# Attention and routing with a rewritten order of tiles, and a centred Wo for the last tile

## The chip, the cores and the metric

One Trainium2 chip, one program on its 8 cores. Two cores share one of the four sequences; each works out the whole attention of its sequence and half of the columns of the output. The metric is the device time in microseconds of the slowest core.

## What is computed

One block of a transformer, with 512 tokens of width 128 per sequence, float32 throughout (`ca`, `sa`, `ga`, `cb`, `sb`, `gb` are rows of a modulation worked out from a conditioning vector):

```
h = layernorm(x) * (1 + ca) + sa
x = x + ga * (attention(h) @ Wo.T)      # 16 heads of 8, rotary, causal
h = layernorm(x) * (1 + cb) + sb
aff = softmax(h @ gate_w.T)             # 8 experts
for each expert e: the 128 tokens with the largest aff[:, e]
    y = (silu(x_in @ w_gate[e].T) * (x_in @ w_up[e].T)) @ w_down[e].T
    out[tokens] += aff * y
x = x + gb * out
```

## The kernel before, in words

**Stages.** Until about 14 us the inputs come in and k, q and their rotated forms are made. Then attention runs in 11 units (`UNITS`): unit 0 and 1 are tile 1 (128 query tokens) with two head sets each, unit 2 is tile 0 with all four, units 3 to 6 are tile 2 and 7 to 10 tile 3, with one head set each. A unit goes through these steps, each on its engine: `first_scores` (TensorE, 658 and 662: scores and causal mask of four row groups i into four PSUM banks), `take_maxima` (VectorE, 1149: four reductions), `turn_maxima` (TensorE, 712), `place_maxima` (VectorE, 1158: the negated maximum goes into q), `second_scores` (TensorE, 677), `exponentiate` (ScalarE, 494, four), `mask_unit` (GpSimd, 356: zeroes above the diagonal of the diagonal tile) and `weigh` (TensorE, 736: probabilities by v). `copy_out` (ScalarE, 502) takes the result out.

**The tail by groups.** Group 0 is tiles 0 and 1, group 1 is tile 2, group 2 is tile 3 (`GROUPS`). A group goes through `heads` (768), `norm_output` (1166, 1168), `normed` (773), `copy_normed` (508), `project` (778, by the gated Wo), `add_residual` (1175), `centre` (1182 to 1189: mean, variance, the centred tile), `centred` (783, a transposition), `copy_turned` (515), `route` (788), `take_logits` (1198, 1203), `soften` (522) and `take_affinity` (1208, 1210); GpSimd makes the reciprocal root in `invert` (362). Beside it the normalised tile is split into three bf16 parts (ScalarE 530 and 536, GpSimd 371, 378, 384).

**Expert 0's ranks.** `spread` (801) turns the affinity of tiles 0 to 2 into rows, three `compare` operations (1263) and six `count` matmuls (814) rank them among each other. When the last tile's affinity is there, `finish_first_ranks` (822) turns it too, four more `compare` (1263) of 128 columns each and four `count` matmuls add it, then `rank` (1290) and `onehot` (1294) follow.

**Experts.** `gather` (953, 961, 970; for expert 0 with `turn_parts`, 931, in it), `gate` (981), `count` (814), `spread_affinity` (for experts 0 and 1 four transpositions, 917; from 2 on one matmul from `aff_rows`, 923), `up` (993), the next `gather`, `scatter` of the expert before (1023), `down` (1007). `turn_halves` (908) stands between the first `gather` and the first `gate`, and `up(0)` waits for ScalarE's copy of it.

**What sets the order.** Each engine's list is written out by hand, and each runs its list strictly in order. Eight PSUM banks go round: the table `BANKS` lists every use in the order in which banks are granted, and a use waits until the one before it in the same bank has been read (`when_free`). `DUMMIES` are short bf16 matmuls of 256 columns (793) that read a constant, placed at `warm` steps; five of 512 columns (`warm_up(WARM_UP[2])`, 617) stand before the last count. SyncE's list of the 16 transfers of expert weights (320 KB each way: two halves per expert) waits for `masked` (unit e) ahead of the first half and for the read of `turn` e + 2 ahead of the second.

Of the kernel before, what the change touches and what calls it, by code (L numbers as in the profile page):

```python
# [15 lines left out]
BF16 = mybir.dt.bfloat16  # L16
# [14 lines left out]
PARTS = 3  # L31
# [21 lines left out]
DUMMIES = (5, 2, 2, 2, 3, 2, 5)  # L53
# [72 lines left out]
def build(nc, x, small, wmod, attn_w, expert_w, rope, bits, out):  # L126
    with ExitStack() as ctx:
# [28 lines left out]
        ones_b = sb("ones_b", [128, 1], BF16)  # L156
        minus_half = sb("minus_half", [128, T])
# [6 lines left out]
        wo_gated = sb("wo_gated", [128, D])  # L164
# [21 lines left out]
        x2_centred = sb("x2_centred", [128, T, D])  # L186
        x2_turned = sb("x2_turned", [128, T, 128])
# [51 lines left out]
        masked = sem("masked")  # L239
# [70 lines left out]
        def _(pool):  # L310
# [7 lines left out]
            pool.memset(ones_b[:, :], 1.0).then_inc(consts, 1)  # L318
            pool.memset(later[:, :], 1.0).then_inc(consts, 1)
            pool.memset(own_parts[:, :], 1.0).then_inc(own_steps, 1)  # L320
            pool.wait_ge(consts, 3)
# [37 lines left out]

            def invert(g):  # L360
# [26 lines left out]
            for u in range(N_UNITS):  # L387
                mask_unit(u)
                if u == 1:
                    pool.wait_ge(gate_steps, 3)  # L390
                    pool.wait_ge(in_vo, 16)
                    pool.tensor_tensor(wo_gated[:, :], gates[:, 0:D], attn_sb[:, 5, :], ALU.mult).then_inc(wo_ready, 1)
                    when_read(pool, "late", 0)
                    pool.tensor_scalar(gate_scaled[:, :], gate_sb, modulate[:, 1, 1:2], None, ALU.mult).then_inc(scaled_ready, 1)
                if u == 7:
                    invert(0)
                if u == 8:
                    normalise(0)
                if u == 9:
                    first_rest(0)  # L400
            second_rest(0)
            invert(1)
            normalise(1)
            first_rest(1)
            invert(2)
            normalise(2)
            first_rest(2)
            second_rest(1)
# [28 lines left out]
        def _(act):  # L437
# [105 lines left out]
            exponentials(1)  # L543
            exponentials(2)
            copy_out(0)
            copy_out(1)
            exponentials(3)
            copy_out(2)
            exponentials(4)
            exponentials(5)  # L550
            exponentials(6)
            copy_out(3)
            exponentials(7, 0, 1)
            copy_normed(0)
            exponentials(7, 1, 4)
            copy_out(4)
            exponentials(8)
            exponentials(9)
            first_part(0)
            exponentials(10, 0, 3)  # L560
            copy_turned(0)
            exponentials(10, 3, 4)
            copy_normed(1)
            soften(0)
            copy_out(5)
            second_part(0)
            copy_out(6)
            copy_turned(1)
            first_part(1)
            copy_normed(2)  # L570
            soften(1)
            second_part(1)
            copy_turned(2)
            first_part(2)
# [22 lines left out]
            act.wait_ge(halves_turned, 1)  # L597
            act.copy(x2_halves[:, :], bank[:, 4, 0:S // 2]).then_inc(halves_ready, 1)
            act.wait_ge(parts_turned, 1)
            act.copy(aff_rows[:, :], bank[0:E * PARTS, 7, 0:S // 2].bitcast(BF16)).then_inc(aff_rows_ready, 1)  # L600
            for e in range(E):
# [6 lines left out]
                if e + 1 < E:  # L608
                    take_gathered(e + 1)
# [3 lines left out]
        def _(pe):  # L613
# [103 lines left out]
            def weigh(w, units):  # L717
# [7 lines left out]
                for u in units:  # L725
# [3 lines left out]
                    for kt in range(t + 1):  # L729
                        if kt == t:  # L730
                            pe.wait_ge(masked, u + 1)
# [684 lines left out]
```

## Time and profile before

| | us |
|---|---|
| median of 3 runs | 117.33 (117.31 to 126.88) |
| the profiled execution | 117.47 |
| its span on the slowest core (core 7) | 115.7 |
| spans of the eight cores | 113.2 to 115.7 |
| TensorE busy on core 7 | 102.4 (89%) |
| VectorE, ScalarE, GpSimd busy | 78.1, 53.6, 33.9 |

The profile is one execution. The span goes from the first to the last instruction of a core; the execution's own time has 1.8 us more around it. A line number is one of the program printed above. In a timeline row the columns are start, duration, engine, line, operation, what is written and read with shapes, a count where equal instructions are merged, and in brackets the idle time before with what ended it. A float32 matmul has two records.

### The profile page before, as it was taken

How to read it: one execution, taken by the hardware profiler on the slowest of the kernel's cores; microseconds unless marked ns; L12 is line 12 of the kernel's file. 1: busy time of each engine (PE TensorE's matmuls, PEld its weight loads, DVE VectorE, ACT ScalarE, POOL GpSimd, SP SyncE). 2: the span in 40 equal slices, each digit the busy share in tenths (PEclk: the TensorE clock that was granted, in tenths of full speed). 3: DMA queues.
4: the chain of work that ended last, by engine and by line, in shares of the span. 5: the costliest groups of instructions: out<-in, count | busy, mean ns of one | idle time of the engine just before them, and what ended most of it. 6: DMA issues, size and time to landing. Idle time of an engine off the chain costs nothing.

```text
span 115.7 us, 4461 instructions; the slowest of 8 cores (113.2 to 115.7 us)
## 1 busy us (share of the span) xinstructions
PE 102.4 (89%) x1816; PEld 81.9 (71%) x1816; DVE 78.1 (67%) x273; ACT 53.6 (46%) x124; POOL 33.9 (29%) x86
## 2 busy tenths in 40 slices
PE   0379998999999999799979886799999999999980
PEld 0347787878775886467758553389899899999960
DVE  4945569998497647188710658787987887978331
ACT  4541748436700885082868443664332532334410
POOL 6140391043560222202281346500303213033110
PEclk9999999999999999999999999999999999999999
DMA  2872000004613988946600000000000000000001
GB/s 65 269 168 88 0 6 3 6 6 121 177 47 119 188 201 207 296 145 157 184 10 0 6 0 0 0 6 0 3 6 0 0 0 6 0 6 0 3 6 45
DMA packets 3764, 7.37 MB, mean 64 GB/s; under 512 B 544, under 2 KB 1056, under 8 KB 3744
## 3 DMA queue, kind: packets, MB, share of 16 engines
q1 hardware_dynamic: 3600, 7.07, 22.6%
q8 instruction: 15, 0.25, 0.8%
q14 instruction: 5, 0.04, 0.2%
q10 hardware_dynamic: 144, 0.01, 0.1%
HBM read 6.95 MB, written 0.13 MB: 61 GB/s over the span
## 4 chain that ended last, share of the span: by engine, by line
PE 76%; DVE 13%; issue 5%; ACT 2%; POOL 1%; DVEq 0%; ACTq 0%
PE bank L677 10%; PE bank L658 9%; PE bank L736 8%; PE bank L993 7%; PE bank L981 6%; PE bank L647 5%; PE bank L712 4%; PE bank L953 4%; PE bank L1007 3%; PE bank L1023 3%; PE bank L662 2%; DVE maxima L1149 2%; PE bank L814 2%; PE bank L923 2%; DVE v_sb L1062 2%
## 5 line engine op out<-in xcount | busy, mean ns | idle before, releaser
L1149 DVE TENSOR_REDUCE maxima<-bank 128x1 f32<-128x384 f32 (+3 forms) x44 | 25.4, 634 | 10.3 <-PE bank L662 10.3
L494 ACT ACTIVATE probs<-bank 128x512 f32<-128x512 f32 (+1 forms) x44 | 21.3, 565 | 16.1 <-PE bank L677 16.1
L356 POOL TENSOR_SCALAR_AFFINE_SELECT probs<-probs 128x512 f32<-128x512 f32 x16 | 10.0, 643 | 29.4 <-ACT probs L494 29.4
L658 PE MATMUL bank<-k_kinds,q_sets 32*128 32x256 f32 (+3 forms) x128 | 14.2, 461 | 0.8 <-issue 0.8
L1304 DVE SCALAR_TENSOR_TENSOR beats<-bank,affinity,later 128x512 bf16<-128x512 f32 (+3 forms) x28 | 13.7, 544 | 0.0
L677 PE MATMUL bank<-q_sets,k_kinds 32*128 32x128 f32 x320 | 13.5, 284 | 0.0
L677 PEld LDWEIGHTS bank<-q_sets,k_kinds 32*128 32x128 f32 x320 | 11.5, 186 | 1.1 <-issue 1.0
L736 PE MATMUL bank<-probs,v_sb 128*32 128x128 f32 x320 | 11.4, 276 | 0.8 <-issue 0.8
L588 ACT ACTIVATE x_exp<-bank,modulate 128x128 f32<-128x128 f32 x8 | 3.7, 459 | 13.5 <-PE bank L953 13.5
L736 PEld LDWEIGHTS bank<-probs,v_sb 128*32 128x32 f32 x320 | 8.3, 109 | 2.1 <-POOL probs L356 1.1
L428 POOL CAST y_parts<-y 128x64 bf16<-128x64 f32 x7 | 1.7, 236 | 26.8 <-DVE y L1349 26.8
L981 PE MATMUL bank<-x_exp,weights 128*128 128x128 f32 x64 | 9.2, 286 | 0.0
L993 PE MATMUL bank<-x_exp,weights 128*128 128x128 f32 x64 | 9.1, 286 | 0.0
L658 PEld LDWEIGHTS bank<-k_kinds,q_sets 32*128 32x128 f32 x128 | 6.1, 184 | 4.0 <-issue 3.0
L1340 DVE TENSOR_TENSOR inner<-bank,silu 128x512 f32<-128x512 f32 (+1 forms) x9 | 5.7, 632 | 4.5 <-PE bank L993 4.5
L993 PEld LDWEIGHTS bank<-x_exp,weights 128*128 128x128 f32 x64 | 7.8, 191 | 1.4 <-issue 1.4
L981 PEld LDWEIGHTS bank<-x_exp,weights 128*128 128x128 f32 x64 | 7.7, 191 | 0.5
L607 ACT ACTIVATE silu<-bank 128x512 f32<-128x512 f32 (+1 forms) x9 | 5.0, 550 | 6.6 <-PE bank L981 6.5
L662 PEld LDWEIGHTS bank<-bits_sb 32*128 32x128 bf16 x256 | 5.2, 92 | 3.3 <-issue 2.4
L953 PE MATMUL bank<-onehot,xn_parts 128*128 128x128 bf16 x96 | 6.7, 219 | 0.0
L647 PE MATMUL bank<-h_t,attn_sb 128*128 128x256 f32 x16 | 6.1, 567 | 0.2 <-ACT h_t L447 0.2
L953 PEld LDWEIGHTS bank<-onehot,xn_parts 128*128 128x128 bf16 x96 | 6.0, 98 | 0.3 <-issue 0.2
(153 smaller groups left out, 174.7 us busy)
## 6 DMA issues: line engine op xcount, KB each, us to landing
weights<-in_expert_w SPq DMA_DIRECT2D x16, 320.0 KB, 4.6
rope_sb<-in_rope SPq DMA_DIRECT2D x2, 256.0 KB, 5.4
x_sb<-in_x SPq DMA_DIRECT2D x1, 256.0 KB, 3.2
attn_sb<-in_attn_w SPq DMA_DIRECT2D x1, 256.0 KB, 3.2
wmod_sb<-in_wmod SPq DMA_DIRECT2D x1, 256.0 KB, 6.1
wmod_sb<-in_wmod SPq DMA_DIRECT2D x1, 128.0 KB, 3.2
attn_sb<-in_attn_w SPq DMA_DIRECT2D x1, 128.0 KB, 5.8
out_x<-result SPq DMA_DIRECT2D x1, 128.0 KB, 1.7
```

Of the source, the lines that this page charges most:

```text
L356: last = pool.affine_select(out=w, in_=w, compare_op=ALU.is_ge, fill=0.0, base=0, pattern=[[0, RT], [1, 128]], channel_multiplier=-1)
L494: act.activation(probs[:, u % 4, i, 0:width(u)], bank[:, bank_of("exp", u, i), 0:width(u)], ACT.Exp, scale=SCALE).then_inc(free[bank_of("e ...
L647: pe.matmul(bank[:, bank_of(name, half), 0:S // 2], attn_sb[:, m, :], h_t[:, columns], start=True, stop=True).then_inc(full[bank_of(name, ...
L658: last = pe.matmul(at[:, n, :], q_sets[rt, j, t * 128:(t + 1) * 128], k_kinds[rt, j // 2, 0:128 * (t + 1)], start=(n == 0), stop=False)
L662: last = pe.matmul(at[:, slot, 128 * t + 32 * c:128 * (t + 1)], shifted[rt, 96 - 32 * c:224 - 32 * c], causal[rt, 0:128 - 32 * c], start=F ...
L677: last = pe.matmul(at[:, slot, kt * 128:(kt + 1) * 128], k_kinds[rt, j // 2, kt * 128:(kt + 1) * 128], q_sets[rt, j, t * 128:(t + 1) * 128 ...
L736: last = pe.matmul(bank[rows(i), k, column:column + 128], v_sb[:, kt, SETS * i + j, :], probs[:, u % 4, i, at:at + 128], start=(u == WEIGH ...
L953: last = pe.matmul(bank[:, 2, 0:SLOTS], xn_parts[:, t, n, :], onehot[:, e % 2, t, :], start=(t == 0 and n == 0), stop=(t == T - 1 and n == ...
L981: last = pe.matmul(tiles_of(to)[:, k, :], weights[:, e, k * 128:(k + 1) * 128], x_exp[:, e % 2, :], start=True, stop=True)
L993: last = pe.matmul(tiles_of(to)[:, k, :], weights[:, e, INNER + k * 128:INNER + (k + 1) * 128], x_exp[:, e % 2, :], start=True, stop=True)
L1149: dve.tensor_reduce(maxima[:, u % 2, first:first + 120 * (len(sets) - 1) + 1:120], score_bank("max", u, i), AX.X, ALU.max).then_inc(free[b ...
L1304: last = dve.scalar_tensor_tensor(out=beats[:, e % 2, t, 0:width], in0=bank[:, 0, t * 128:S], scalar=affinity[:, t, e:e + 1], in1=later[:, ...
```

## The change

Four things are changed.

1. **Orders and banks.** The lists of TensorE, VectorE, ScalarE and GpSimd and the table `BANKS` are new. Among others `turn_maxima(3)` and `turn_maxima(4)` come earlier, `first_scores(7)` comes after `weigh(2)`, `weigh(8)`, `turn_maxima(10)`, `centred(0)` and `normed(1)` come ahead of `second_scores(10)`, and VectorE treats group 1 (`add_residual(1)`, `variance(1)`, `centre(1)`) ahead of `take_logits(0)`. The `warm` steps have 19 dummies in six places instead of 21 in seven.
2. **The last tile.** GpSimd's gated Wo is followed by ScalarE's `centre_weights` (its row means and the centred copy), so `project(2)` is one matmul of 256 columns that gives the projection and the centred projection. VectorE prepares `x_last`, the last tile of x less its mean, early on. The centred tile is then one addition; variance, reciprocal root and x2 itself are worked out beside.
3. **The last tile's comparison.** The affinity of tile 3 is compared as a scalar per row with the spread row of tiles 0 to 2 in one operation of 384 columns, and with its own spread tile in one of 128. What it beats is subtracted in the count by a column of minus ones. The last unit's mask is made per row group.
4. **Moves at the first expert.** `turn_parts` and `turn_halves` are issued after `gather(1)` instead of ahead of `gate(0)` and are copied later; `up(0)` waits for neither. The spread of expert 2 is four transpositions instead of one matmul.

The diff, cut to its core:

```diff
-DUMMIES = (5, 2, 2, 2, 3, 2, 5)
+DUMMIES = (2, 2, 3, 5, 2, 5)
 (POOL)
+            def mask_last(i):
+                t, u = T - 1, N_UNITS - 1
+                when_read(pool, "exp", u, i)
+                w = probs[:, u % 4, i, 128 * t:128 * (t + 1)]
+                pool.affine_select(out=w, in_=w, compare_op=ALU.is_ge, fill=0.0, base=0,
+                                   pattern=[[1, 128]], channel_multiplier=-1).then_inc(masked_last, 1)
+            mask_unit(0)
+            gate_weights()
+            mask_unit(1) ... mask_unit(6)
+            scale_gate()
+            mask_unit(7)
+            invert(0)
+            mask_unit(8)
+            mask_unit(9)
+            normalise(0)
+            mask_last(0) ... mask_last(3)
 (ACT)
+            def centre_weights():
+                act.wait_ge(wo_ready, 1)
+                act.activation(wo_scratch[:, :], wo_gated[:, 0:D], ACT.Copy, scale=-1.0 / D,
+                               accum_out=wo_mean[:, :]).then_inc(wo_ready, 1)
+                act.wait_ge(wo_ready, 2)
+                act.activation(wo_gated[:, D:2 * D], wo_gated[:, 0:D], ACT.Identity, bias=wo_mean[:, :],
+                               scale=1.0).then_inc(wo_ready, 1)
 (PE, project of group 2)
+                        last = pe.matmul(bank[:, k, 0:2 * D], o_t[:, T - 1, :], wo_gated[:, :], start=True, stop=True)
 (PE, order, new)
+            first_scores(3) second_scores(1) finish("gates", 0) turn_maxima(2) first_scores(4)
+            turn_maxima(3) weigh(0, (0,)) second_scores(2) first_scores(5) finish("shift", 0)
+            turn_maxima(4) weigh(1, (1,)) first_scores(6) second_scores(3) weigh(2, (2,))
+            first_scores(7) second_scores(4) turn_maxima(5) finish("heads", 0) turn_maxima(6)
+            second_scores(5) finish("normed", 0) first_scores(8) weigh(3, (3,)) second_scores(6)
+            turn_maxima(7) weigh(3, (4,)) first_scores(9) second_scores(7) weigh(4, (5,))
+            finish("project", 0) turn_maxima(8) first_scores(10) weigh(4, (6,)) second_scores(8)
+            turn_maxima(9) weigh(5, (7,)) finish("heads", 1) second_scores(9) weigh(5, (8,))
+            turn_maxima(10) finish("centred", 0) finish("normed", 1) second_scores(10)
+            finish: project 1, warm 0; weigh(6, (9,)); finish route 0; weigh(6, (10,));
+            finish: centred 1, heads 2, normed 2, route 1, project 2, warm 1, centred 2, route 2,
+                    spread 0, warm 2, warm 3, warm 4, warm 5, count 0, self 0
+            warm_up(WARM_UP[2], bank_of("warm", 5))
+            when_read(pe, "spread", 0)
+            for j in range(T - 1):
+                pe.matmul(at[:, j:j + 1], beats[:, 0, T - 2, (j + 1) * 128:(j + 2) * 128], minus_b[:, :], ...)
+            when_read(pe, "self", 0)
+            pe.matmul(at[:, T - 1:T], beats[:, 0, T - 1, 0:128], ones_b[:, :], ...)
 (PE, experts)
-            turn_halves()          # ahead of gate(0)
-                if e == 0:
-                    turn_parts()   # inside gather(0)
+                if e == 0:         # after gather(1), ahead of down(0)
+                    turn_parts()
+                    turn_halves()
-                if e < 2:
+                if e < 3:          # spread_affinity: four transpositions
 (DVE)
+            dve.tensor_scalar(x_last[:, :], x_sb[:, T - 1, :], moments[:, 0, T - 1, 0:1], None, ALU.subtract)
+            add_residual(1)
+            variance(1)
+            centre(1)
+            take_logits(0)
+            norm_output(2)
+            take_affinity(0)
+            take_logits(1)
+            centre_last()          # x2_centred = bank[:, k, D:2 * D] + x_last
+            variance_last()        # bn_stats, bn_aggr, add EPS of that
+            take_affinity(1)
+            take_logits(2)
             three compare operations of tiles 0 to 2
+            take_affinity(2)
+            add_last()
+            fixed_early[:, 0:T - 1] = after - beaten_early
+            dve.scalar_tensor_tensor(out=beats[:, 0, T - 2, 128:512], in0=bank[:, bank_of("spread", 0), 0:384],
+                                     scalar=affinity[:, T - 1, 0:1], in1=later[:, 128:512], op0=ALU.is_ge, ...)
+            dve.scalar_tensor_tensor(out=beats[:, 0, T - 1, 0:128], in0=bank[:, bank_of("self", 0), 0:128],
+                                     scalar=affinity[:, T - 1, 0:1], in1=later[:, 0:128], op0=ALU.is_le, ...)
+            fixed_early[:, T - 1:T] = after + beaten - beaten (one operation of one column)
```

## Rows read from the trace of the kernel before

**Rows 1.** Span of the slowest core, with its mean granted clock.
```profile
core 7: 115.7 us, clock 0.998
```

**Rows 2.** Busy time of core 7 by stage: TensorE, weight load, VectorE, ScalarE, GpSimd.
```profile
14.00:63.10 49.10, 47.07 (x1157) 35.91 (x1156) 32.39 (x74) 27.64 (x66) 15.70 (x26) 1.00 0.42 110
63.10:75.40 12.30, 9.73 (x94) 6.04 (x95) 8.22 (x45) 5.75 (x22) 6.03 (x15) 1.00 0.00 1
75.40:110.10 34.70, 34.64 (x513) 31.91 (x514) 27.34 (x123) 13.58 (x27) 7.43 (x27) 1.00 0.01 2
```

**Rows 3.** Timeline of core 7, TensorE: first_scores(7), second_scores(3), first_scores(10).
```profile
34.17 1.93 PE L658 MATMUL bank<-k_kinds,q_sets 32*128 32x512 f32 x7
...
36.37 0.39 PE L677 MATMUL bank<-q_sets,k_kinds 32*128 32x128 f32 x3
...
51.28 1.14 PE L658 MATMUL bank<-k_kinds,q_sets 32*128 32x512 f32 x8
```

**Rows 4.** Timeline of core 7, VectorE, ScalarE and GpSimd in attention.
```profile
31.32 2.39 POOL L356 TENSOR_SCALAR_AFFINE_SELECT probs<-probs 128x512 f32<-128x512 f32 x4 [1.35 <-ACT probs L494]
...
52.61 2.48 DVE L1149 TENSOR_REDUCE maxima<-bank 128x1 f32<-128x512 f32 x4 [0.98 <-PE bank L662]
...
57.07 2.07 ACT L494 ACTIVATE probs<-bank 128x512 f32<-128x512 f32 x4 [0.39 <-PE bank L677]
```

**Rows 5.** TensorE's waits for nothing the profile shows, core 7.
```profile
47.51 0.70 PE L658 MATMUL bank<-k_kinds,q_sets 32*128 32x512 f32 x3 [0.79 <-issue]
...
58.62 0.49 PE L736 MATMUL bank<-probs,v_sb 128*32 128x128 f32 x9 [0.79 <-issue]
```

**Rows 6.** The same on core 0, and the page's row on one queue.
```profile
52.45 0.63 PE L736 MATMUL bank<-probs,v_sb 128*32 128x128 f32 x13 [0.56 <-issue]
...
q8 instruction: 15, 0.25, 0.8%
```

**Rows 7.** Timeline of core 7, last tile: heads, centring, reciprocal root, logits, affinity.
```profile
65.98 0.41 PE L768 MATMUL bank<-ident,o_raw 128*128 128x128 f32 x2 [0.15 <-ACT o_raw L502]
...
68.94 0.28 DVE L1175 TENSOR_TENSOR x<-bank,x_sb 128x128 f32<-128x128 f32 x1
...
70.03 0.56 POOL L362 TENSOR_TENSOR rstd<-var,minus_half 128x1 f32<-128x1 f32 x1 [2.00 <-DVE var L1187]
...
71.44 0.23 DVE L1198 SCALAR_TENSOR_TENSOR logits<-bank,rstd,logit_shift 128x8 f32<-128x8 f32 x1
...
72.52 0.17 DVE L1210 TENSOR_TENSOR affinity<-soft 128x8 f32<-128x8 f32 x1
```

**Rows 8.** Timeline of core 7: comparison, warm-up, spread and gather.
```profile
70.06 0.61 DVE L1263 SCALAR_TENSOR_TENSOR beats<-bank,affinity,later 128x384 bf16<-128x384 f32 x1
...
72.90 1.24 PE L617 MATMUL bank<-ident_b 128*128 128x512 bf16 x5
...
74.75 0.62 PE L917 MATMUL bank<-ident,affinity 128*128 128x128 f32 x4
...
75.39 0.83 PE L953 MATMUL bank<-onehot,xn_parts 128*128 128x128 bf16 x12
```

**Rows 9.** Timeline of core 7, first expert.
```profile
76.25 0.46 ACT L588 ACTIVATE x_exp<-bank,modulate 128x128 f32<-128x128 f32 x1 [1.97 <-PE bank L953]
...
76.81 0.42 PE L908 MATMUL bank<-ident,x_own 128*128 128x128 f32 x2
...
77.06 1.06 PE L981 MATMUL bank<-x_exp,weights 128*128 128x128 f32 x8
...
78.28 0.38 PE L923 MATMUL bank<-aff_rows,own_parts 24*128 24x512 bf16 x1
...
82.49 0.40 PE L814 MATMUL bank<-ones_b,beats 128*128 128x1 bf16 x10
```

**Rows 10.** Core 1: TensorE, granted clock and DMA by stretch; its five wide dummies.
```profile
68.00:72.00 4.00, 3.35 (x20) 0.71 0.00 0
...
71.04 2.28 PE L617 MATMUL bank<-ident_b 128*128 128x512 bf16 x5
```

More of the change, by code:

```diff
@@ L543, in _ @@
             exponentials(1)
+            copy_out(0)
             exponentials(2)
-            copy_out(0)
+            centre_weights()
             copy_out(1)
-            exponentials(3)
+            exponentials(3, 0, 3)
             copy_out(2)
+            exponentials(3, 3, 4)
             exponentials(4)
-            exponentials(5)
-            exponentials(6)
+            exponentials(5, 0, 2)
+            copy_normed(0)
+            exponentials(5, 2, 4)
+            exponentials(6, 0, 3)
             copy_out(3)
-            exponentials(7, 0, 1)
-            copy_normed(0)
-            exponentials(7, 1, 4)
+            exponentials(6, 3, 4)
+            exponentials(7)
             copy_out(4)
@@ L558, in _ @@
             exponentials(9)
+            copy_turned(0)
+            copy_normed(1)
+            exponentials(10)
+            copy_out(5)
             first_part(0)
[L560 to L566, printed above, removed]
             copy_out(6)
             copy_turned(1)
+            soften(0)
+            copy_normed(2)
             first_part(1)
-            copy_normed(2)
             soften(1)
+            copy_turned(2)
+            second_part(0)
+            first_part(2)
             second_part(1)
-            copy_turned(2)
-            first_part(2)
             soften(2)
@@ L801, in finish @@
                         last = pe.transpose(tiles_of(k)[:, t, :], affinity[:, t, 0:1].to_broadcast([128, 128]), ident[:, :])
+                elif name == "self":
+                    pe.wait_ge(aff_ready, 3)
+                    last = pe.transpose(bank[:, k, 0:128], affinity[:, T - 1, 0:1].to_broadcast([128, 128]), ident[:, :])
                 elif name == "count":
-                    pe.wait_ge(consts, 4)
+                    pe.wait_ge(consts, 5)
                     pe.wait_ge(beats_early, 1)
                     for j in range(T - 1):
-                        count_tile(bank[:, k, j:j + 1], 0, j)
+                        for i in range(j + 1):
+                            pe.matmul(bank[:, k, j:j + 1], beats[:, 0, i, (j - i) * 128:(j - i + 1) * 128], ones_b[:, :],
+                                      start=(j == 0), stop=False)
                 if name != "count":
@@ L841, in _ @@
             second_scores(1)
+            finish("gates", 0)
             turn_maxima(2)
             first_scores(4)
+            turn_maxima(3)
+            weigh(0, (0,))
             second_scores(2)
+            first_scores(5)
             finish("shift", 0)
-            weigh(0, (0,))
-            first_scores(5)
+            turn_maxima(4)
+            weigh(1, (1,))
             first_scores(6)
-            weigh(1, (1,))
-            turn_maxima(3)
-            turn_maxima(4)
-            turn_maxima(5)
-            first_scores(7)
             second_scores(3)
             weigh(2, (2,))
+            first_scores(7)
             second_scores(4)
+            turn_maxima(5)
+            finish("heads", 0)
             turn_maxima(6)
-            finish("heads", 0)
             second_scores(5)
+            finish("normed", 0)
             first_scores(8)
@@ L866, in _ @@
             second_scores(7)
-            finish("normed", 0)
+            weigh(4, (5,))
+            finish("project", 0)
             turn_maxima(8)
-            weigh(4, (5,))
             first_scores(10)
@@ L907, in turn_halves @@
                 for column in range(T // 2):
[L908 removed]
+                    last = pe.transpose(bank[:, 7, 256 + column * 128:256 + (column + 1) * 128], x2_own[:, column, :], ident[:, :])
                 last.then_inc(halves_turned, 1)
@@ L1273, in _ @@
             last.then_inc(beats_early, 1)
[L1274 removed]
+            take_affinity(2)
+            add_last()
             dve.wait_ge(beats_early, 1)
[L1276 to L1277 removed]
+            dve.tensor_tensor(fixed_early[:, 0:T - 1], after[:, 0:T - 1], beaten_early[:, 0:T - 1],
+                              ALU.subtract).then_inc(rank_steps, 1)
             dve.wait_ge(in_bits, 16)
             dve.wait_ge(aff_ready, 3)
[L1281 to L1284 removed]
+            dve.scalar_tensor_tensor(out=beats[:, 0, T - 2, 128:512], in0=bank[:, bank_of("spread", 0), 0:384],
+                                     scalar=affinity[:, T - 1, 0:1], in1=later[:, 128:512], op0=ALU.is_ge, op1=ALU.mult,
+                                     accum_out=beaten[:, 0, 0:1]).then_inc(free[bank_of("spread", 0)], 1)
+            when_full(dve, "self", 0)
+            dve.scalar_tensor_tensor(out=beats[:, 0, T - 1, 0:128], in0=bank[:, bank_of("self", 0), 0:128],
+                                     scalar=affinity[:, T - 1, 0:1], in1=later[:, 0:128], op0=ALU.is_le, op1=ALU.mult,
+                                     accum_out=beaten[:, 0, T - 1:T]).then_inc(free[bank_of("self", 0)], 1)
+            when_read(dve, "spread", 0)
+            when_read(dve, "self", 0)
+            dve.scalar_tensor_tensor(out=fixed_early[:, T - 1:T], in0=after[:, T - 1:T], scalar=beaten[:, 0, 0:1],
+                                     in1=beaten[:, 0, T - 1:T], op0=ALU.add, op1=ALU.subtract).then_inc(beats_ready, 1)
+            dve.wait_ge(beats_ready, 1)
             dve.wait_ge(rank_steps, 1)
[L1286 to L1288 removed]
             when_full(dve, "count", 0)
[L1290 removed]
+            dve.tensor_tensor(rank[:, 0, :], bank[:, bank_of("count", 0), 0:T], fixed_early[:, :],
                               ALU.add).then_inc(free[bank_of("count", 0)], 1)
```

210 lines of the change are left out of this document (114 added, 96 removed), and 26 rows, old and new, of the table BANKS.

## The prediction

> **What bounds the kernel now.** First the spans by core: core 7 is the slowest, at full clock [rows 1]. Then the busy time by stage [rows 2]: from 14 to 63.1 us TensorE is busy 47.1 of 49.1 us, VectorE 32.4 and ScalarE 27.6; from 63.1 to 75.4 it is busy 9.7 of 12.3 us, part of it dummies, and no engine is full; from 75.4 to 110.1 it is busy 34.6 of 34.7 us. So there are three regimes: attention, where TensorE is the bound and a gain can come only from its waits; the tail of the last tile, a chain of short steps on all engines; the experts, where each TensorE step lengthens the kernel one for one. "Busy" hides short waits, since matmuls that wait behind each other merge in a row. The timeline shows them.
>
> **Attention.** The largest wait with a cause in the program is first_scores(7): its first seven matmuls take 1.93 us and second_scores(3) begins 2.20 us after the start (36.37 less 34.17), while the equal first_scores(10) takes 1.14 for eight and 1.2 until the next step (34.17 and 51.28 in [rows 3]). Three turn_maxima stand straight ahead of it, and its banks wait for VectorE, which has unit 6's reductions and three place_maxima to do. That is 1.0 us. second_scores(4) waits too, behind ScalarE, for less than half of that.
>
> For the new order I walked the engines' lists on paper from 14.0 us, each step beginning when its engine is free, its inputs are there, and the bank's use before it has been read. Durations are those of before: four reductions 2.48 us, four exponentials 2.07, the four masks of unit 2 2.39 [rows 4]; on TensorE first_scores 1.2 us at tile 3 [rows 3] and 0.9 at tile 2, second_scores 1.1 and 0.85, weigh 1.0 and 0.8, a turn 0.35. Results, as end of the same set of steps, before and new, with the unexplained waits (below) taken out of before:
> - through turn_maxima(2): 26.9 and 26.9. The first half doesn't change: what the new order of VectorE gives (unit 1's reductions in one piece) it takes by 0.3 at second_scores(0).
> - through second_scores(5): 41.35 and 40.35. first_scores(7) and second_scores(4) no longer wait. New waits: weigh(2) 0.3 for the mask of unit 2 (GpSimd's 2.39 us end at 35.0, TensorE is there at 34.75).
> - through second_scores(7) and normed(0): 48.5 and 47.4, with a new wait of 0.5 at first_scores(8), whose fourth bank is turn 6's and is read only after norm_output(0) and a reduction.
> - through the last weigh, (6, (10,)): 62.7 and 61.3. No step waits after first_scores(8). 0.4 of this is dummies: 5 ahead of the last weigh become 2, and the weigh no longer stands behind the mask.
>
> That is 1.4 us. A walk leaves out what each of some forty hand-overs adds, so I take 1.1, and 0.4 to 1.8 as its ends. The added operations here cost nothing by the walk: x_last (one VectorE operation, 0.3) lies under the first projections, where VectorE waits 2.0 us; centre_weights (two ScalarE operations, 0.3 and 0.4) ends at 33.3, and copy_out(1) after it at 33.6, ahead of second_scores(3) at 33.9. If that cover is gone it costs 0.3.
>
> **Two waits that no edit touches.** On core 7 TensorE stands still at 46.7 and at 57.8, 0.79 us each with "issue" as its reason, about 1.7 and 1.05 us with the slowing around them [rows 5]. Other cores show the same halts at the same places of the list, or one between the two [rows 6]: second_scores and weigh are complete there, no semaphore is awaited. The three places are 123 and 120 matmuls apart, 240 to 250 recorded instructions, and the instruction queue q8 moved 15 packets with 0.25 MB, some 17 KB each [rows 6]. I read this as fetches of instructions that come late while expert weights fill the DMA queues (share 0.42 over this stage, [rows 2]). The new list has as many instructions, and SyncE issues the same sixteen transfers, the last two about 2 us earlier. So I leave both halts in the sum: 0. As bounds, they vanish (-2.7) or one more comes (+1.0). The Trainium skill, Runtime: NRT & Kernel Launch, section Instruction fetch mechanics, says that the sequencer fetches the next page by its own DMA queue while the present one runs and that the cost is mostly hidden; this trace differs, with 0.79 us twice. By that rule the halts belong to something in the order and may go with it: that is a rival below.
>
> **The tail, to the last affinity.** I count from the end of the last weigh, W (65.44 before). The copy, heads (65.98), norm, normed and the copy of that stay as they are, to W + 2.4 [rows 7]. Then project(2): before it ends at W + 2.9, but its addition runs at 68.94, W + 3.5, since VectorE's list has the group before in front. New, group 1 is through earlier, the matmul of 256 columns adds 0.1 to 0.2, and the centred addition runs at W + 3.05. Before, logits come 2.50 us after the addition (71.44 less 68.94), by statistics 0.3, aggregate 0.2, variance and centring 0.3, and then transposition, copy and route 1.5. New, transposition, copy and route end at W + 4.5, and beside them statistics, variance and GpSimd's root end later: 0.8 of VectorE, then 0.56 [rows 7] give W + 4.65. Logits start at W + 4.7 instead of 6.0: 1.3 gained. Part is given back. The three comparisons of tiles 0 to 2 (0.61, 0.48 and 0.34 us, in all 1.3, the first in [rows 8]) lay in the shadow of that transposition; now they stand between take_logits(2) and take_affinity(2), where ScalarE's exponential needs only 0.45. So logits to affinity, 1.25 before (71.44 to 72.69), becomes 2.0. The affinity is there at T = W + 6.7 instead of 7.25: 0.55 gained. If all of the comparisons were hidden it would be 1.3, and if the copies of ScalarE come in the way (it has four between copy_normed(2) and soften(2)) it would be 0.2.
>
> **From the affinity to gather(0).** Before 2.70 us (72.69 to 75.39, [rows 7, 8]): transposition, four comparisons 1.2, count 0.3, fixed and rank 0.3, one-hot. New on VectorE: add_last 0.2, fixed_early 0.15, 384 columns 0.6 with its read, 128 columns 0.35, one column 0.15: T + 1.5. On TensorE the five wide dummies take 1.24 us [rows 8] from T + 0.25, so the four last counts run at T + 1.5 to 1.7, and rank at T + 1.8 instead of 2.1. spread(1), 0.62 [rows 8], and gather follow at T + 2.45: 0.25 gained, 0 to 0.5 as bounds. The 15 narrow dummies ahead of count(0) end at W + 6.6 and cost 0.05. The tail gains 0.75 in all.
>
> **The first expert.** turn_halves (0.3) and turn_parts (0.3) leave the place ahead of gate(0). x_exp starts 76.25, takes 0.46, and gate(0) starts at 77.06 behind turn_halves [rows 9]; it could start at 76.8. That is -0.3. But both steps are issued again after gather(1), where TensorE has no free time: +0.6. spread(2) becomes four transpositions, 0.62 [rows 8] instead of 0.32 to 0.38 [rows 9]: +0.25. count(2) at 82.49 before waited for VectorE's comparisons, about 0.1 after TensorE was free, which now covers that much: -0.1. Sum +0.45, rounded to +0.5; the two added waits of scatter(0) find their copies done and cost nothing. From then on TensorE is full [rows 2], so it is carried to the end. Its ends: 0 and +0.8.
>
> **Sum.** -1.1 - 0.75 + 0.5 = -1.35 against the profiled execution of 117.47, so 116.1; that execution is 0.14 over the median, so 116.0 against the median of 117.33.
>
> **Rivals.**
> (A) The halts go with the order. For it: they are of different length on different cores, and the weights come some 2 us earlier, so the second may find the queues empty. Against: the same places on all cores, a fixed number of instructions apart. The slowest core would lose 1.5 to 2.7 us more: about 113.9.
> (B) The order gives nothing. The new banks are granted as tightly as the old, first_scores(8) and weigh(2) wait longer than the walk says, and only the tail is gained, against the +0.5 of the first expert. For it: waits of 0.1 to 0.2 are everywhere in the old order too. 117.1.
> (C) TensorE's clock. On core 1 the granted clock fell to its lower level, 1.2 GHz, after the busy attention, mean 0.71 from 68 to 72 us, and the five wide dummies took 2.28 us instead of 1.24 [rows 8, 10]; cores at full clock did the same list. The new list has 2 dummies instead of 7 between heads(2) and spread. If the fall comes right behind W on all cores and lasts into gate(0), the wide dummies cost 1.04 more, four steps of the chain 0.15 each, and spread(1), gather(0) and gate(0), together 2.5 us [rows 8, 9], the same again: +4.1, so 120.1. It decides once the low clock lasts past gather(0); if it ends before, as on core 1, it costs 0.5 to 1.2. Against it: the wide dummies still stand there, and core 7 held its clock. The Trainium skill, TensorE: Matmul & The Clock Gate, section HAM oscillation, says that a kernel with repeated waits of TensorE between its bursts is throttled again each time; core 1's 0.71 agrees, core 7's 1.00 does not.
> (D) The tail's gain is cancelled: the affinity waits for ScalarE. It is inside my range (116.8).
>
> **How the numbers follow.** My forecast 116.0 has 0.6, A 0.18, B and D 0.16, C 0.06. The forecast's own ends, adding the bounds as if half of them came together, are 114.9 and 117.0; the range takes in most of A and B: 114.0 to 117.6. A measurement can tell about 2% from no change, 2.35 us, so the line to faster is at 114.98. A is faster, and 0.08 of my own case: 0.26. Slower, over 119.7, is C with part of it left out: 0.04. The rest, 0.70, lies within 2%.
>
> **What would show it.** Right: first_scores(7) in 1.2 us; weigh(2) with a short wait for GpSimd and first_scores(8) with one for VectorE; the last weigh 1 to 1.5 us earlier counted from first_scores(0), halts aside; logits of tile 3 at W + 4.7 with the root as releaser, affinity at W + 6.7; gather(0) at W + 9.2; and from gather(0) to count(2), 7.1 us before, 7.6. Wrong: waits on ScalarE or VectorE at units 3 to 6; the halts gone, or a third; a granted clock below 1 between the last weigh and gate(0) on core 7; TensorE idle between up(0) and gate(1), so that the moved steps cost nothing.

## The result

The changed kernel took 117.81 us in the median of 10 runs, the kernel before 117.23 in the median of 10 beside it: ratio 1.0062, 95% interval 1.0038 to 1.0087. It is slower by 0.6%, where 116.0 and a gain of 1.1% were forecast, and it lies 0.2 us above the range. The ratio leaves out one slow execution of each kernel (126.88 and 128.95 us; in the latter two cores had a mean granted clock of 0.82).

Spans of the cores in the profiled execution, 117.79 us:

```profile
core 1: 115.8 us, clock 0.971
core 2: 115.2 us, clock 0.985
core 3: 115.2 us, clock 0.970
core 4: 115.0 us, clock 0.970
...
core 6: 112.4 us, clock 0.985
core 7: 112.8 us, clock 1.000
```

The clocks say where to look: in the profiled execution of the kernel before the slowest core held 0.998 [rows 1]; now only core 7 holds its clock. The stretches of core 1, the slowest (the stretch, its length, TensorE's busy time with its instructions, the granted clock, DMA share, GB/s):

```profile
64.00:66.00 2.00, 1.02 (x6) 1.00 0.00 0
66.00:68.00 2.00, 1.23 (x6) 0.73 0.00 0
68.00:70.00 2.00, 2.00 (x10) 0.50 0.00 0
70.00:72.00 2.00, 2.00 (x11) 0.50 0.00 0
72.00:74.00 2.00, 2.00 (x14) 0.56 0.00 0
```

TensorE was idle for half of 64 to 66 us, then the clock fell to 1.2 GHz, and it stays there for nearly 7 us although TensorE is busy without a gap from 68 on. What it is busy with stands in the timeline of core 1:

```profile
63.95 0.41 PE L811 MATMUL bank<-ident,o_raw 128*128 128x128 f32 x2 [0.22 <-ACT o_raw L531]
...
69.03 3.41 PE L840 MATMUL bank<-ident_b 128*128 128x256 bf16 x15
...
70.79 0.17 DVE L1291 TENSOR_TENSOR affinity<-soft 128x8 f32<-128x8 f32 x1
...
72.44 0.46 PE L851 MATMUL bank<-ident,affinity 128*128 128x128 f32 x1
...
72.68 1.77 PE L658 MATMUL bank<-ident_b 128*128 128x512 bf16 x5
...
75.27 0.83 PE L998 MATMUL bank<-onehot,xn_parts 128*128 128x128 bf16 x12 [0.24 <-DVE onehot L1384]
```

and, at full clock, in that of core 7:

```profile
63.26 0.41 PE L811 MATMUL bank<-ident,o_raw 128*128 128x128 f32 x2 [0.21 <-ACT o_raw L531]
...
65.92 0.29 DVE L1256 TENSOR_TENSOR x_centred<-bank,x_last 128x128 f32<-128x128 f32 x1 [0.54 <-PE bank L826]
...
67.02 0.56 POOL L386 TENSOR_TENSOR rstd<-var,minus_half 128x1 f32<-128x1 f32 x1 [3.05 <-DVE var L1266]
...
67.68 0.23 DVE L1279 SCALAR_TENSOR_TENSOR logits<-bank,rstd,logit_shift 128x8 f32<-128x8 f32 x1 [0.46 <-POOL rstd L386]
...
67.72 1.80 PE L840 MATMUL bank<-ident_b 128*128 128x256 bf16 x15
...
69.46 0.40 DVE L1291 TENSOR_TENSOR affinity<-soft 128x8 f32<-128x8 f32 x1
...
70.01 0.29 PE L851 MATMUL bank<-ident,affinity 128*128 128x128 f32 x1 [0.23 <-DVE affinity L1291]
...
72.20 0.83 PE L998 MATMUL bank<-onehot,xn_parts 128*128 128x128 bf16 x12 [0.17 <-DVE onehot L1384]
```

The fifteen narrow dummies (840) stand ahead of the count and of the transposition of the last affinity (851). They take 1.80 us on core 7 and 3.41 on core 1. On core 7 they are done when the affinity comes; on core 1 the affinity starts at 70.79 and its transposition at 72.44, 1.65 later instead of 0.55. Then the five wide dummies follow. From the start of the affinity to gather(0) it is 2.74 us on core 7 and 4.48 on core 1; in the kernel before 2.87 ([rows 7, 8]: 72.52 to 75.39), and there the clock fell on three cores of eight (3.39 to 3.61 us) where now it fell on seven (3.22 to 4.48).

The profiled execution of the kernel before is not typical in this. In 47 other executions of it, timed beside the experiments below, 2 to 8 cores have a mean clock below 0.99, most often 6 to 8, and the slowest core is nearly always among them, at 0.98 (lowest 0.971). In nine executions of the changed kernel, the profiled one among them, 6 to 8 cores are below 0.99, and the slowest core always stands at 0.97. So it is less the number of falls that the change raised than their length on the core that sets the time. A mean of 0.985 over a span of 113 us is 3.4 us at half clock, one of 0.970 is 6.8 us.

By stage, read from the start of the first step to the start of the last on each core:

| us | before | after | forecast of the difference |
|---|---|---|---|
| first_scores(0) to heads(2), eight cores | 49.9 to 51.9 | 48.5 to 51.4 | -1.1 |
| heads(2) to the last affinity | 6.53 | 6.20 at full clock, 6.5 to 7.2 on the others | -0.55 |
| affinity to gather(0), full clock | 2.87 | 2.74 | -0.25 |
| the same, clock fallen | 3.4 to 3.6 (3 cores) | 3.2 to 4.5 (7 cores) | 0 |
| gather(0) to count(2) | 7.10 | 7.42 | +0.5 |
| count(2) to the end of the span | 33.3 to 33.8 | 33.1 to 33.2 | 0 |

### The profile page after: what moved, and what is told of

Read it like the earlier page. It is cut to its first block, busy times and chain, and to the rows that moved or that the text cites. A ratio compares the mean times of both kernels' runs of the same rounds, so it can differ in the third digit from the quotient of the medians.

```text
span 115.8 us, 4467 instructions; the slowest of 8 cores (112.4 to 115.8 us)
## 1 busy us (share of the span) xinstructions
PE 102.7 (89%) x1817; PEld 83.8 (72%) x1817; DVE 78.5 (68%) x270; ACT 54.7 (47%) x127; POOL 34.2 (30%) x90
## 4 chain that ended last, share of the span: by engine, by line
PE 80%; DVE 9%; DMA 3%; issue 3%; ACT 1%; POOL 1%; DVEq 0%; ACTq 0%
PE bank L718 11%; PE bank L779 9%; PE bank L1026 8%; PE bank L699 7%; PE bank L1035 7%; DVE maxima L1203 5%; PE bank L688 5%; PE bank L998 5%; PE bank L1049 4%; PE bank L753 3%; DMA x_sb<-in_x 3%; PE bank L840 3%; PE bank L1068 3%; PE bank L703 2%; PE bank L866 1%
## 5 line engine op out<-in xcount | busy, mean ns | idle before, releaser
L361 POOL TENSOR_SCALAR_AFFINE_SELECT probs<-probs 128x512 f32<-128x512 f32 x15 | 9.3, 635 | 26.9 <-ACT probs L523 24.1
L718 PE MATMUL bank<-q_sets,k_kinds 32*128 32x128 f32 x320 | 14.2, 286 | 1.0 <-issue 0.7
L699 PE MATMUL bank<-k_kinds,q_sets 32*128 32x256 f32 (+3 forms) x128 | 12.1, 461 | 0.1
L699 PEld LDWEIGHTS bank<-k_kinds,q_sets 32*128 32x128 f32 x128 | 5.4, 184 | 2.2 <-issue 2.1
L753 PE MATMUL bank<-ident,maxima 128*32 128x128 f32 x128 | 5.8, 280 | 0.4 <-DVE maxima L1203 0.3
```

Source lines behind the costliest of these rows:

```text
L361: last = pool.affine_select(out=w, in_=w, compare_op=ALU.is_ge, fill=0.0, base=0, pattern=[[0, RT], [1, 128]], channel_multiplier=-1)
L699: last = pe.matmul(at[:, n, :], q_sets[rt, j, t * 128:(t + 1) * 128], k_kinds[rt, j // 2, 0:128 * (t + 1)], start=(n == 0), stop=False)
L718: last = pe.matmul(at[:, slot, kt * 128:(kt + 1) * 128], k_kinds[rt, j // 2, kt * 128:(kt + 1) * 128], q_sets[rt, j, t * 128:(t + 1) * 128 ...
L753: last = pe.matmul(bank[rows(i), k, n * 128:(n + 1) * 128], maxima[:, u % 2, j * 128 + i * ROWS:j * 128 + (i + 1) * ROWS], ident[:, :], st ...
```

## The experiments

Each timed kernel ran beside the kernel before on the same chip; ratios are to it. "Tail" below is from heads(2) to gather(0), 8.94 us in the changed kernel at full clock and 9.40 before.

**1. More dummies early.** The late fifteen stay. Three `warm` steps are added in bank 2, in the table `BANKS` too, and one is lengthened:

```diff
-DUMMIES = (2, 2, 3, 5, 2, 5)
+DUMMIES = (2, 4, 3, 5, 2, 5, 5, 2, 3)
             finish("heads", 2)
+            finish("warm", 6)
...
             finish("route", 1)
+            finish("warm", 7)
...
             finish("centred", 2)
+            finish("warm", 8)
```

> The changed kernel with 12 more narrow dummies (5 behind heads(2), 2 behind route(1), 3 behind centred(2), and 4 instead of 2 behind project(2)), in places where TensorE waits anyway. Theory 'clock': the granted clock stays at 1.00 between the last weigh and gate(0) on most cores, so from the last affinity to gather(0) takes 2.7 to 2.9 us on most cores instead of 3.2 to 4.5, and the time falls by 0.7 to 1.5 us, ratio to the kernel before 0.99 to 1.00. Rival 'dummies are not the cause' (the fall comes from the order as such): as many cores fall, the time stays within 0.2 us of the changed kernel, ratio 1.006.

Measured: 114.85 us, ratio 0.9841 (0.9796 to 0.9886). Granted clock of core 4, now the slowest, by stretch, and its late dummies:

```profile
62.00:66.00 4.00, 3.56 (x63) 1.00 0.02 4
66.00:70.00 4.00, 3.77 (x29) 1.00 0.00 0
70.00:74.00 4.00, 3.61 (x39) 1.00 0.00 0
```

```profile
68.83 1.80 PE L840 MATMUL bank<-ident_b 128*128 128x256 bf16 x15
71.12 0.29 PE L851 MATMUL bank<-ident,affinity 128*128 128x128 f32 x1 [0.22 <-DVE affinity L1294]
```

All eight cores keep the clock in the tail and take 6.20 and 2.74 us for its two parts, to 0.01 us. Dummies in TensorE's gaps cost nothing, and their lack cost the whole gain: theory "clock" holds, and by more than it expected (0.99 to 1.00).

**2. Few dummies late.** Two `warm` steps left out, two shortened, no wide dummies:

```diff
-DUMMIES = (2, 2, 3, 5, 2, 5)
+DUMMIES = (2, 2, 2, 0, 0, 2)     # the steps with 0 are left out
-WARM_UP = (0, 0, 5)
+WARM_UP = (0, 0, 0)
```

> The changed kernel with 4 instead of 15 narrow dummies between spread(0) and count(0), and without the five wide ones. Theory 'queue': the dummies at half clock stand in front of count and self (3.4 us for 15 on core 1), so without them the affinity-to-gather step falls to 2.7 to 2.9 us on all cores even where the clock is low, and the time falls by 0.5 to 1 us. Rival 'the clock pays them back': with fewer dummies the low clock lasts past gather(0) into gate(0) and up(0); gather(0) to count(2), 7.4 us, grows by 1 us or more and the time stays or rises.

Measured: 118.61 us, ratio 1.0147 (1.0102 to 1.0192). Core 7, span 117.7, whose clock fell first:

```profile
76.00:78.00 2.00, 2.00 (x19) 0.50 0.00 0
78.00:80.00 2.00, 2.00 (x12) 0.50 0.04 8
80.00:82.00 2.00, 2.00 (x26) 0.74 0.01 4
```

```profile
72.83 1.49 PE L996 MATMUL bank<-onehot,xn_parts 128*128 128x128 bf16 x12
...
74.97 2.04 PE L1024 MATMUL bank<-x_exp,weights 128*128 128x128 f32 x8
...
78.00 1.91 PE L1033 MATMUL bank<-x_exp,weights 128*128 128x128 f32 x8
```

Both halves of the pair of theories come true at once. Affinity to gather(0) is 2.59 to 2.84 us on all eight cores, so the late dummies are what stands in the way (narrow and wide ones were left out together, so their shares are not told apart). But gather(0) to count(2) becomes 8.1 to 10.9 us, since the steps there run at the low clock: on core 7 gate(0) takes 2.04 us instead of 1.13 and up(0) 1.91 instead of 1.06. The rival wins on time: late dummies are a cost that buys the clock back before the experts.

**3. Fewer dummies in the kernel before.** Four `warm` steps left out and one shortened between the last weigh and the last affinity:

```diff
-DUMMIES = (5, 2, 2, 2, 3, 2, 5)
+DUMMIES = (5, 0, 0, 0, 2, 0, 5)     # the steps with 0 are left out
```

> The kernel before with 2 instead of 11 narrow dummies between the last weigh and the affinity of tile 3 (5 and 5 others kept). Theory 'clock': the granted clock falls on 6 or more of 8 cores instead of 3, affinity to gather(0) takes 3.4 us or more on them instead of 2.87, and the time rises by 0.4 to 0.8 us, ratio 1.003 to 1.007. Rival (the fall belongs to the changed order): 2 to 4 cores as before and a ratio of 1.000.

Measured: 118.07 us, ratio 1.0088 (1.0052 to 1.0125). Cores 1 and 6:

```profile
core 1: 113.1 us, clock 0.968
...
core 6: 116.0 us, clock 0.971
```

The clock fell on all eight (0.968 to 0.971), and affinity to gather(0) is 3.47 to 3.67 us. The ratio is above the 1.003 to 1.007 expected. That all eight fell says little by itself, as 6 to 8 do in most executions of the kernel before. What is new is a mean of 0.97 on every core where 0.985 is usual, the length seen on the slow cores of the changed kernel. The long fall doesn't need the changed order.

**4. More dummies in the kernel before.**

```diff
-DUMMIES = (5, 2, 2, 2, 3, 2, 5)
+DUMMIES = (5, 2, 3, 2, 6, 4, 5)
```

> The kernel before with 6 more narrow dummies (one behind centred(1), three behind project(2), two behind centred(2)). Theory 'clock': the three cores of eight whose clock fell in the tail keep 1.00; they were not always the slowest, so the time falls by 0 to 0.6 us, ratio 0.995 to 1.000. The step from this kernel to the changed one with more dummies (0.984) is then what the change is worth with the clock held: 1.1 to 1.8 us. Rival: the dummies lie in the way of the chain at full clock and the time rises, ratio over 1.002.

Measured: 117.12 us, ratio 0.9954 (0.9923 to 0.9985). In the profiled execution no core's clock falls in the tail, which is 9.40 us on all. So the falls cost the kernel before about 0.5 us (1 less 0.9954). By the ratios of experiment 1 and of its repetition below, they cost the changed kernel 2.0 to 2.6 us (1.0062 less 0.9887 or 0.9841). With the clock held on both sides the change is worth the step from 0.9954 to 0.9841 or 0.9887, 0.7 to 1.1%, 0.8 to 1.3 us, where this run's text expected 1.1 to 1.8 and the forecast was 1.35. The three ratios come from three chips, and each has an interval of 0.003 to 0.005 to either side, so these differences are estimates.

**5. One gap only.** Of experiment 1 only the five dummies behind heads(2).

> The changed kernel with 5 more narrow dummies in one place only, behind heads(2), where TensorE is idle for 0.8 us. If this first gap behind the last weigh is what lets the clock fall, it stays at 1.00 on 6 or more cores. If the whole stretch up to spread(0) counts, some 3 to 6 cores still fall, but later than in the changed kernel (66 us or after), and heads(2) to affinity is 6.2 on most.

Measured: one execution, 115.86 us; seven cores hold the clock, with a tail of 8.94. On core 4 it fell:

```profile
64.00:66.00 2.00, 1.23 (x7) 0.97 0.00 0
66.00:68.00 2.00, 2.00 (x11) 0.50 0.00 0
68.00:70.00 2.00, 2.00 (x19) 0.68 0.00 0
```

Its tail is 10.1. So five dummies in the 0.8 us of idle TensorE between heads(2) and normed(2) take seven falls down to one. No other gap was filled alone, and this is one execution, so whether this gap counts for more than the others is not shown. Before the change two dummies stood there; the change took them out and put none in their place.

**6. The moved steps.** turn_parts and turn_halves back ahead of gate(0):

```diff
                 if e == 0:
-                    pe.wait_ge(apart, 5)
+                    turn_parts()
...
             gather(0)
+            turn_halves()
             for e in range(E):
...
-                if e == 0:
-                    turn_parts()
-                    turn_halves()
-                elif e < E - 1:
+                if 0 < e < E - 1:
```

> The changed kernel with turn_parts and turn_halves back ahead of gate(0), and their copies back ahead of the first silu. By the prediction's step: gather(0) to count(2) is 0.3 to 0.4 us shorter than 7.42, that is 7.05 to 7.1, and the time 0.3 to 0.4 us shorter. Rival: the count(2)-to-end stretch, which is 33.1 in the changed kernel against 33.5 before, grows back by the same 0.3 to 0.4, and the move is worth nothing.

Measured: 117.18 us, ratio 0.9975 (0.9934 to 1.0016), against 1.0062 for the changed kernel. Gather(0) to count(2) is 7.08 us on every core instead of 7.42, and count(2) to the end stays at 33.1 to 33.4. The rival is out; the move costs 0.34 us. The step between the two ratios, 0.9%, is about 1 us and more than the move accounts for; the two were not timed side by side, and the rest is open.

**7. Both edits together.** Experiment 1 with experiment 6.

> The changed kernel with both edits of the first call: 12 more narrow dummies early in the tail, and turn_parts and turn_halves back ahead of gate(0). If the two are independent, the granted clock is 1.00 on most cores, heads(2) to gather(0) takes 8.94 us and gather(0) to count(2) 7.08, and the time is 0.3 to 0.4 us under that of the first edit alone: ratio to the kernel before 0.978 to 0.982. Rival: the two copies of ScalarE ahead of the first silu come in the way at full clock; then gather(0) to count(2) stays at 7.4 and the ratio at 0.984.

Measured: 115.96 us, ratio 0.9871 (0.9831 to 0.9911): over the expected 0.978 to 0.982, though the stages are as expected (8.94 and 7.08 us on all cores). First_scores(0) to heads(2) was 50.8 us on its slowest core. So both were timed again on one chip.

> The changed kernel with 12 more narrow dummies, timed again on the same chip as the next kernel. Expected again 0.984 of the kernel before, clock 1.00 on all cores.

> The same with turn_parts and turn_halves back ahead of gate(0), on the same chip. The profiles say 0.34 us less from gather(0) to count(2) (7.08 against 7.42) and the same after it; so 0.3 us faster than its neighbour, ratio 0.981. Rival from the two first timings (0.987 against 0.984, intervals overlapping): no difference or slower, because the slowest core is set by TensorE's halts, which the draw of each run makes larger than 0.3 us.

Measured: 115.30 us, ratio 0.9887 (0.9849 to 0.9926), for the first, and 114.27 us, ratio 0.9773 (0.9734 to 0.9811), for the second. The second is faster on the same chip, by more than the stages account for (1.1% against 0.3%); on other chips the order was the other way round. The sign of the 0.34 us rests on the stages, not on these times. Both beat the kernel before in each timing, and so the changed one.

**8. No transfers of seven experts.** The changed kernel and the one before, each with expert 0's weights alone transferred and used for all eight experts; fourteen transfers are left out, so the output is that of another computation.

```diff
-            for e in range(E):
+            for e in range(1):
                 sp.wait_ge(masked, e + 1)
...
-                pe.wait_ge(in_expert[e], 32)
+                pe.wait_ge(in_expert[0], 32)
```

and `weights[:, 0, ...]` for `weights[:, e, ...]` in `gate`, `up` and `down`.

> The changed kernel with only expert 0's weights transferred, and used for all eight experts; the other 14 transfers are left out. Theory 'late fetch': TensorE's halts of 0.3 us and more in attention with no releaser are gone on all cores, and first_scores(0) to heads(2) takes 48.4 to 48.7 us on all eight. Rival (the halts belong to the order of the instructions): they are there as before, 48.5 to 51.4.

> The kernel before with only expert 0's weights transferred, and used for all eight experts. Theory 'late fetch': no halts, first_scores(0) to heads(2) 49.0 to 49.3 us on all cores; the difference to the changed kernel without them, 0.5 to 0.8 us, is what the new order of attention gives, its 3 fewer dummies included (the prediction took 1.1). Rival: halts as before, 49.9 to 51.9.

Measured, one execution each: 115.28 and 115.26 us. First_scores(0) to heads(2) is 48.44 to 48.51 us in all eight cores of the changed kernel and 48.96 to 49.05 in those of the one before; no halt is left. Two things follow. TensorE's halts in attention need the transfers. And the new order of attention, its 3 fewer dummies included, is worth 0.5 us. The dummies are most of that. These are the first dummies and the weigh behind them, on core 2 of the kernel before and then of the changed one:

```profile
60.90 0.71 PE L793 MATMUL bank<-ident_b 128*128 128x256 bf16 x5
61.54 1.08 PE L736 MATMUL bank<-probs,v_sb 128*32 128x128 f32 x32
```

```profile
59.17 0.38 PE L840 MATMUL bank<-ident_b 128*128 128x256 bf16 x2
59.48 1.08 PE L779 MATMUL bank<-probs,v_sb 128*32 128x128 f32 x32
```

From the first dummy to the weigh are 0.64 us against 0.31. So 0.33 of the 0.5 are the dummies and about 0.2 the order.

**9. Shifted instructions.** In the kernel before, ahead of first_scores(0):

```diff
+            when_free(pe, "max", 0, 0)
+            for _ in range(30):
+                pe.matmul(bank[:, 3, 0:8], ident_b[:, :], ident_b[:, 0:8], start=True, stop=True)
             first_scores(0)
```

> The kernel before with 30 tiny matmuls (60 recorded instructions) ahead of first_scores(0). Theory 'blocks of instructions': the halts without a releaser come 30 matmuls earlier in the list: not at the third matmul of first_scores(9), the twelfth of weigh(6) and the last eight of weigh(7), but in weigh of unit 4 or turn 7, in second_scores(7) to first_scores(10), and in second_scores(9). Rival (the halts belong to these steps): the same three places. The whole runs about 0.8 us later.

Measured: one execution, 117.56 us. The halts of 0.5 us and more, in the timeline of core 4, and of core 6 (core 2 has one at the same place as core 6):

```profile
56.37 0.50 PE L677 MATMUL bank<-q_sets,k_kinds 32*128 32x128 f32 x6 [0.56 <-issue]
```

```profile
51.80 0.69 PE L658 MATMUL bank<-k_kinds,q_sets 32*128 32x512 f32 x1 [0.51 <-issue]
```

They stand six matmuls ahead of the end of second_scores(9) and behind the sixth of first_scores(10), each 29 or 30 matmuls ahead of where they stood (the ninth-last of weigh(7) and the twelfth of weigh(6), [rows 5, 6]). The halts are tied to the count of instructions, not to a step. The two kernels of the comparison show the same. Counted from the start of first_scores(0), every halt of 0.2 us or more in attention comes after 802, 925 or 1045 matmul records on the cores of the kernel before and after 560, 802 or 1046 on those of the changed one, and there the last of these lies in second_scores(9) and not in weigh(7).

## Why the prediction was wrong

**The step that failed** is the clock. The sum gives the fallen clock nothing: my text took "5 ahead of the last weigh become 2" as a gain of 0.4, let "the 15 narrow dummies ahead of count(0)" end in time at a cost of 0.05, and put rival (C) at 0.06, as a case that decides only once the low clock reaches gate(0). It priced the milder case, "0.5 to 1.2 if it ends before", and then gave it no chance and no place in the sum, although the kernel before showed it on core 1 [rows 10] and on two more. The mechanism, that few dummies between heads(2) and spread let the clock fall, stood in the text. The runs put numbers to it. It fell on seven cores; the tail then takes 9.9 to 11.3 us instead of 8.94, so 1.0 to 2.4 more. On cores 1, 3 and 4, at a mean of 0.970 or 0.971, it takes 11.1 to 11.3, on the four others 9.9 to 10.1. The upper end is above my 1.2, since I had doubled the five wide dummies but not the fifteen narrow ones, 1.80 us that become 3.41 and stand ahead of the count. I also argued "against it: core 7 held its clock", from one of the cores on which it had not fallen. Had I read the clock of all eight cores, a fall on the slowest would have been the likely case, at the price that the kernel before shows for it: a tail of 9.9 to 10.1 us instead of 9.40, so 0.5 to 0.7, and 116.6 to 116.8 in all. That would still have been a microsecond short. What no row of the one trace showed is that with fewer dummies the low clock lasts twice as long, and that the kernel's usual 117.2 already holds a short fall, worth 0.5 us by experiment 4.

The Trainium skill, TensorE: Matmul & The Clock Gate, section HAM oscillation, says that TensorE's waits between bursts bring the throttle back. The seven falls after the idle stretch behind heads(2), and their absence once dummies fill the gaps, agree with it; core 7, which has the same idle stretch of 0.8 us and keeps 1.00, does not.

**Attention.** The wait that the walk named is gone: first_scores(7) no longer waits.

```profile
37.40 1.14 PE L699 MATMUL bank<-k_kinds,q_sets 32*128 32x512 f32 x8
```

is core 1's; [rows 3] had 1.93 us for seven. The size was off: 0.5 us by experiment 8, where I took 1.1 and walked 1.4. With the 0.33 us of the dummies taken out, which I had at 0.4, the order gives 0.2 instead of 1.0, and my lower end of 0.4 holds only by the dummies. The cut of 0.3 for hand-overs was not the point; the walk has waits in the wrong places. Two steps of the kernel before on core 2, second_scores(0) and second_scores(10), in experiment 8:

```profile
20.53 1.62 PE L677 MATMUL bank<-q_sets,k_kinds 32*128 32x128 f32 x32
...
56.53 1.17 PE L677 MATMUL bank<-q_sets,k_kinds 32*128 32x128 f32 x32
```

and the same two of the changed one:

```profile
20.96 1.48 PE L718 MATMUL bank<-q_sets,k_kinds 32*128 32x128 f32 x32 [0.24 <-DVE q_sets L1212]
...
57.38 1.53 PE L718 MATMUL bank<-q_sets,k_kinds 32*128 32x128 f32 x32
```

second_scores(0) starts 0.4 us later, and through turn_maxima(2) the changed kernel is 0.3 behind where the walk had them equal. Through second_scores(5) it is 0.2 to 0.3 ahead and not 1.0, since that step now takes 1.04 to 1.13 us to the next instead of 0.77. Then second_scores(10) takes 1.46 to the next instead of 1.10, though "No step waits after first_scores(8)". The wait of weigh(2) for GpSimd came as forecast, 0.29 us; that of first_scores(8) was to be 0.5 and is 0.1.

**The two halts.** Leaving them in the sum was right, and the reading as late fetches is borne out as far as a trace can: they go with the transfers (experiment 8) and move with the count of instructions (experiment 9). Rival (A) fell. They are of 0.5 to 1.5 us in the changed kernel, on core 2 for instance

```profile
46.47 1.14 PE L699 MATMUL bank<-k_kinds,q_sets 32*128 32x512 f32 x8 [1.49 <-issue]
...
57.18 0.48 PE L718 MATMUL bank<-q_sets,k_kinds 32*128 32x128 f32 x2 [0.74 <-issue]
```

and they spread first_scores(0) to heads(2) over 2.8 us between cores. The Trainium skill, Runtime: NRT & Kernel Launch, section Instruction fetch mechanics, says that such a fetch is mostly hidden. If the halts are such fetches, then here, with the transfers of weights under way, none to two of them a core are not. No row shows a fetch itself beside a halt.

**The last tile, at full clock.** From heads(2) to the affinity 0.33 us were gained, I had 0.55. The root is the releaser of the logits as forecast, but the centred addition comes at 2.66 us behind heads(2) instead of 2.5, the matmul of 256 columns taking 0.67 us, and the logits at 4.42 instead of 4.15. That the three comparisons now stand between logits and affinity is right: 1.78 us from one to the other (67.68 to 69.46) against 1.08 before [rows 7]. From the affinity to gather(0) it was 0.13 and not 0.25.

**The first expert.** +0.32 instead of +0.5. gate(0) does start earlier, by 0.2 (1.47 behind gather(0) instead of 1.67), and the rest is longer by 0.52. Both parts were right in kind and too large: 0.3 for the first and 0.75 for the rest. From count(2) to the last scatter matmul the changed kernel is 0.13 us shorter (29.82 against 29.95); where that comes from is open.

**Rival (B)**, the order gives nothing, is nearly true: of the 1.1 us 0.5 came, 0.33 of it from dummies. Taken at full clock, the terms are -0.5, -0.46 and +0.32 with 0.1 to 0.4 less at the end, some -0.9 us, and experiments 1 and 4 measure 0.8 to 1.3.

## What to carry to other kernels

Read the granted clock of every core in each stretch where TensorE waits, and in more than one execution, before costing a change of that stretch. The slowest of eight sets the time. Here the profiled execution showed three falls where most others had six to eight, and the mean clock of the slowest core, 0.985 or 0.970, told more than the number of falls. Put dummies into the gaps just behind a busy stage, where they hide; a block of dummies ahead of a step on the chain is free only at full clock, and takes twice as long at the very time when it is needed. A step that is moved out of an idle place into a stage where its engine is full is paid for there.

## What the runs showed of the hardware that was not expected

- The same list of instructions keeps the clock on one core and loses it on another, and where it falls varies by core (from 65.5 to 68.6 us in the changed kernel). Twelve narrow dummies more, about 1.3 us of work in idle places, turned seven falls into none.
- TensorE's halts without a releaser, up to 1.5 us, sit at places some 120 or 240 matmuls apart, move when 30 matmuls are put ahead of them, and vanish when the 14 later transfers of weights are left out. With them gone both kernels run at 115.3 us, though on most cores of both the clock fell (means of 0.970 to 0.985).
